# Second attention: the scale of the exps from a register of ScalarE instead of a column in SBUF

## The diff under test

ScalarE loads the value of partition 0 of the column into a register once, before the groups, and every exp names the register as its scale where it named the column. The column has the same value in all partitions. Nothing else differs.

```diff
@@ -1728,6 +1728,9 @@
                 act.wait_ge(ready, 1)
                 route.weigh(act)
 
+                exp_scale = act.alloc_register("at_exp_scale")
+                act.reg_load(exp_scale, keep["exp_scale"][0:1, 0:1].bitcast(I32))
+
                 def out_copy(g, qc):
...
-                            ev.done(act.activation(ex[:, v % NE, 0:width], so[:, v % NST, 0:width], ACT.Exp, scale=keep["exp_scale"][:, 0:1]), "ex")
+                            ev.done(act.activation(ex[:, v % NE, 0:width], so[:, v % NST, 0:width], ACT.Exp, scale=exp_scale), "ex")
```

## The program it belongs to

```python
x = L0_attn_x                                   # (4, 2048, 256)
...
xn = _layernorm(x, axis=-1)
# _L1_attn_ref(xn, ...)
q = (jnp.einsum('btc,dc->btd', x, wq) + bq).reshape(B, T, H, hd).transpose(0, 2, 1, 3)
k = (jnp.einsum('btc,dc->btd', x, wk) + bk).reshape(B, T, H, hd).transpose(0, 2, 1, 3)
v = (jnp.einsum('btc,dc->btd', x, wv) + bv).reshape(B, T, H, hd).transpose(0, 2, 1, 3)
...
q, k = _apply_rope(q, k, sin, cos)
scale = 1.0 / np.sqrt(hd)
att = jnp.einsum('bhtd,bhsd->bhts', q, k) * scale
causal = jnp.tril(jnp.ones((T, T), dtype=bool))
att = jnp.where(causal[None, None], att, -jnp.inf)
att = jax.nn.softmax(att, axis=-1)
y = jnp.einsum('bhts,bhsd->bhtd', att, v)
```

## The kernel as it stood

| | before |
|---|---|
| time, median of 3 runs | 3219.13 us (3217.91 to 3226.62) |
| span of the profiled execution | 3214.5 us |
| TensorE (PE) busy | 2893.3 us, 90% |
| VectorE (DVE) busy | 2555.0 us, 79% |
| ScalarE (ACT) busy | 2044.4 us, 64% |
| exps of the second attention (L1746) | 2304, 1336.3 us busy, 679 ns mean |
| maxima of the second attention (L1784) | 1280, 1284.5 us busy, 1060 ns mean |

### Its profile

The page is one execution under the profiler, slowest core; times in us unless marked ns, Lnnn a source line. Parts: engine busy times, 40 slices in busy tenths (PEclk is TensorE's granted clock), DMA queues, the critical chain, the costliest instruction groups (busy, mean ns, idle before and its releaser), DMA issues. The chain is left out here.

```text
span 3214.5 us, 66525 instructions
## 1 busy us (share of the span) xinstructions
PE 2893.3 (90%) x26519; PEld 1757.1 (55%) x26520; DVE 2555.0 (79%) x3560; ACT 2044.4 (64%) x3430; POOL 674.3 (21%) x1035
## 2 busy tenths in 40 slices
PE   5888888872899999999999999999899999999987
PEld 3555555550334443344344434434388888888975
DVE  4888888877899999999999999999265665666567
ACT  2555555540699999999999999999732232333234
POOL 1333333341222322000000000000132343332300
PEclk9999999985899999999999999999999999999999
DMA  2223333325223112222220122202121222212349
GB/s 76 69 86 89 88 91 93 93 86 102 51 55 54 36 24 54 54 54 53 54 53 17 43 54 54 53 22 87 52 68 34 71 80 73 68 42 70 103 150 309
DMA packets 252583, 230.21 MB, mean 72 GB/s; under 512 B 60908, under 2 KB 234988, under 8 KB 252012
## 3 DMA queue, kind: packets, MB, share of 16 engines
q1 hardware_dynamic: 235896, 192.32, 22.9%
q0 software_dynamic: 16384, 33.64, 3.3%
HBM read 124.21 MB, written 101.06 MB: 70 GB/s over the span
## 5 line engine op out<-in xcount | busy, mean ns | idle before, releaser
L1746 ACT ACTIVATE at_ex<-at_so,keep_exp_scale 128x512 f32<-128x512 f32 (+1 forms) x2304 | 1336.3, 679 | 203.6 <-PE at_so L1582 115.8
L1784 DVE TENSOR_REDUCE at_best<-at_p 128x2 f32<-128x1024 f32 (+3 forms) x1280 | 1284.5, 1060 | 111.1 <-PE at_p L1602 80.9
L1621 PE MATMUL at_so<-at_qs,at_ks 50*128 50x512 f16 (+3 forms) x2560 | 734.3, 352 | 33.0 <-ACT at_ex L1746 32.6
L1602 PE MATMUL at_p<-at_ks,at_qs 48*128 48x512 f16 (+3 forms) x2560 | 681.4, 358 | 50.6 <-DVE at_best L1784 49.4
L1692 PE MATMUL at_so<-at_ex,at_vs 128*32 128x256 f32 (+2 forms) x8704 | 697.2, 392 | 0.0
L2020 ACT ACTIVATE e_hh<-e_hb,e_b1now 128x512 fp32r<-128x512 f32 x256 | 176.4, 689 | 519.0 <-PE e_hb L1954 504.6
L1621 PEld LDWEIGHTS at_so<-at_qs,at_ks 50*128 50x128 f16 x2560 | 208.2, 93 | 517.6 <-ACT at_ex L1746 339.4
L1257 POOL DMA_INDIRECT e_xg<-s_xn,e_token x128 | 143.4, 1121 | 1359.5 <-DVE e_token L1252 1235.0
L1984 PE MATMUL e_ob<-e_w2h,e_hh 128*128 128x256 f32 x1024 | 295.3, 288 | 15.1 <-DVE e_og L2091 15.1
L1986 PE MATMUL e_ob<-e_w2h,e_hl 128*128 128x256 f32 x1024 | 291.8, 285 | 0.0
L1985 PE MATMUL e_ob<-e_w2l,e_hh 128*128 128x256 f32 x1024 | 291.7, 285 | 0.0
(11 more groups left out here) (267 smaller groups left out, 4498.6 us busy)
## 6 DMA issues: line engine op xcount, KB each, us to landing
s_v<-a_v SPq DMA_DIRECT2D x64, 256.0 KB, 3.0
s_qk<-a_part SPq DMA_DIRECT2D x128, 128.0 KB, 2.4
at_vs<-s_v SPq DMA_DIRECT2D x32, 512.0 KB, 10.3
s_eo<-at_empty SPq DMA_DIRECT2D x16, 1024.0 KB, 7.6
e_w<-w SPq DMA_DIRECT2D x16, 1024.0 KB, 7.7
f_rows<-s_eo SPq DMA_DIRECT2D x32, 512.0 KB, 8.0
at_qs<-s_qk SPq DMA_DIRECT2D x96, 128.0 KB, 4.4
at_ks<-s_qk SPq DMA_DIRECT2D x96, 128.0 KB, 7.2
```

The source lines that it names most:

```text
L1602: last = pe.matmul(out, qs[rows, buf, p, qt * P:(qt + 1) * P], ks[rows, buf, p, ch * SEG:ch * SEG + w], start=True, stop=ch != qc)
L1621: last = pe.matmul(so[:, v % NST, at:at + w], ks[rows, r, p, kt * P:(kt + 1) * P], qs[rows, r, p, q0:q0 + w], start=True, stop=not diag)
L1746: ev.done(act.activation(ex[:, v % NE, 0:width], so[:, v % NST, 0:width], ACT.Exp, scale=keep["exp_scale"][:, 0:1]), "ex")
L1784: last = dve.tensor_reduce(best[:, row:row + PAIRS * TT + 1:PAIRS * TT, ch], p1[:, at % NP1, :, to:to + w], AX, ALU.max)
```

## A guess before measuring

ScalarE's exps were taken to pace the second attention, VectorE's maxima close behind. Of 230 us shed by ScalarE, at most about 120 us could come through and 80 us was expected: 3140 us, range 3085 to 3200 us.

## On the chip

Faster: a run takes 0.83% less time than it did.

The change makes the kernel slightly faster: 3192.18 us (3189.91 to 3203.13) against 3219.97 us, medians of four runs each, a ratio of 0.9917 (95% interval 0.9901 to 0.9934), or 27.8 us less. The profiled execution took a span of 3191.1 us against 3214.5 us, 23.4 us less.

A forecast was written before the change was run, and what follows sets the result against it.

The forecast's parts named there:

- Its weight loads [...] wait 307.6 us for ScalarE to free a score bank [...] So the exp is the first limit and the maxima on VectorE the second: Second attention: weight loads wait 307.6 us for ScalarE, 92.9 us for VectorE; exps limit first, maxima close behind.
- TensorE's share is made of pipelined records: Second attention: TensorE's 95% busy share consists of pipelined records, so ScalarE at 91% was taken to pace.
- I take the exp with a register to behave like that copy: about 100 ns less each: ScalarE's 2304 exps: each behaves like a same-shape PSUM copy without a column, 594 ns against 705 ns.
- the 230 us that were to go from ScalarE's time: ScalarE's exps: about 100 ns less on each of 2304, 230 us in all, 14 us per group.
- I expect about two thirds, 80 us: Second attention: expected saving, about two thirds of at most about 120 us, as VectorE still waits now and then.
- some 120 us in which VectorE was idle: Busy stretch: VectorE idle 8 to 9%, 77.4 + 24.2 us of it waiting for TensorE's scores; caps the saving.
- The stretch: Busy stretch of the page's slices, taken as 18 x 80.4 = 1447 us.
- The other side, a register that costs more at every exp than the column did, for 3265 us: ScalarE's sequencer rereads the register at each of 2304 exps, say 20 ns more: 3265 us; slower given 0.05.

The follow-up runs named there:

- the run in which ScalarE was 56% busy: Kernel after, with half of the columns in the exps (from the second group on) and in the maxima: 3079.92 us, 0.9567 of before.
- the second column: Kernel before, with each exp also naming a column of zeros as its bias: 3319.69 us, 1.0319 of before.

## Afterwards

### Why the direction was right and the size three times too large

**Main cause.** The exps held the kernel back by only some 30 us in all, since TensorE's own stream and VectorE's maxima already set most of the pace; the rest of what the exps shed was never on the path. With the register and also half of the columns in each exp, the exps' busy time went from 1336.3 to 771.4 us, 565 us less, and the kernel took 3187.35 us, 30 us less than the kernel before. With the column left in and the maxima over half of their columns, VectorE's maxima shed 520 us, about as much, and the kernel took 3141.84 us, 79 us less. The second attention runs in 16 like groups. One took 92.9 us before and 91.6 us with the register; from there, half of the columns in the exps brought it to 91.0 us, in the maxima to 86.8 us, and in the value product of TensorE, where the clock stayed full, to 87.7 to 88.0 us.

In the long runs of full tiles, where the exps did set the pace, TensorE stood just behind. Two exps with the column took 1.14 us there, and a half step of TensorE (scores of two heads, the maxima's scores, a block of values) takes 1.11 us with the register, and still 1.11 us with the exps and the maxima both cut to half. So 0.03 us of the 0.16 us by which two exps in a row got shorter could be used. Elsewhere the exps were mostly not the limit: in 37 of the 72 pairs of exps of a group, about half of its time, they began as far apart, within 0.04 us, with the column, with the register and with half of the columns (mean of twelve groups of each trace). Over the kernel the exps' busy time fell by 153.8 us (1336.3 to 1182.5) and ScalarE's wait before them rose by 130.3 us (203.6 to 333.9): a net of 23.5 us, against 23.4 us of the span and 27.8 us of the median.

**"Its weight loads [...] wait 307.6 us for ScalarE to free a score bank [...] So the exp is the first limit and the maxima on VectorE the second": this step failed.** Of two cuts of like size, that in the maxima gave 79 us and that in the exps 30 us, so the maxima were the nearer limit. Such a wait of a weight load is the gap between two weight loads put down to the semaphore that came last, and the value matmuls (0.64 us for eight) run during it. It was 382.5 us in the kernel after, which is faster, and 0.41 us gaps of the same name stood in the run in which ScalarE was 56% busy. The score matmuls' own idle time for the exps was 32.6 us, and it fell to 6.1 us. That is near the gain of the change, but partly by luck: with the maxima over half of their columns it fell from 40.8 to 27.1 us by the register, and the kernel gained some 30 us.

**"TensorE's share is made of pipelined records": true, but by little.** From the first to the last score the stage took 1485 us before (820.7 to 2306.1 us) and 1361 us with the exps and the maxima both at half of their columns (805.2 to 2165.9 us), so TensorE's stream truly filled at most 1361 / 1485 = 92% of it, not 95%. That was still too much to leave out of the sum. The Trainium skill (Perfetto Trace Analysis, the note at its head) warns that matmul busy time is a bad metric for the distance to the roofline since matmuls are pipelined, and points to the share of peak work and to the weight loads' busy share instead. Here the weight loads were busy 40% of a stretch before and 42% in the run with both cut; the matmuls' share, off by three points, told more. The weight loads' waits, 307.6 us, were off by a factor of ten from the 30 us that the exps had to give.

**"I take the exp with a register to behave like that copy: about 100 ns less each": this held for a single exp.** Its length fell from 705 to 599 ns, and a copy of that shape takes 596. Back to back it saves a little less: four exps took 2.41 us before and 2.06 us after, and in the traces each began 0.57 us after the one ahead of it before and 0.49 us after, 80 ns less. Of the 230 us that were to go from ScalarE's time, 153.8 us of busy time went, as more exps stood alone behind a wait for scores (286 before, 442 after). The Trainium skill (ScalarE: Activation LUTs, the section What ACT_TABLE_LOAD costs) gives about 93 ns for each per-partition pointer operand, and an overlap of about 93 ns between neighbours; this case shows 106 ns for one exp alone and 80 ns in a row, and overlaps of 0.13 us with the column and 0.11 us with the register.

**"I expect about two thirds, 80 us", of some 120 us in which VectorE was idle: this step failed too.** This is the term that was mis-sized: 80 us was forecast and 27.8 us measured. The sum let VectorE's wait for scores go with the exps. But VectorE's idle time before the maxima fell from 111.1 to 95.9 us only, and to 88.5 us with the exps at half of their columns, so most of it does not hang on the exps; that it is TensorE's fixed order is likely and not shown by itself. VectorE does hold the kernel back, but in other places than the exps: with the maxima over half of the columns the kernel with the column took 3141.84 us and the one with the register 3109.42 us, so that the register is worth some 30 us with or without VectorE in the way. ScalarE came to 82.5% and not to about 77, for which the numbers given make (0.91 x 1447 - 230) / (1447 - 80) = 80%. The stretch was misread too, to no effect: 17 of the page's slices stand at 9 tenths, the twelfth to the 28th, and not 18, and from the first score to the last the stage takes 1485 us and not 1447, 8 to 9% of which is 119 to 134 us.

**The other side, a register that costs more at every exp than the column did, for 3265 us: it did not happen.** The exps took 599 ns, and copies without any column 596.

What stays open is what a shorter stream of TensorE would give to the whole kernel: with half of the value product's columns the granted clock itself fell, and the kernel took 3279.63 us. In the four groups of it at full clock 3.6 to 3.9 us of 91.6 went; over 16 groups that would be some 60 us, an estimate.

### What to carry to other kernels

Do not read the room for a shorter helper from the waits of TensorE's weight loads, which go on beside busy matmuls and are put down to whoever signalled last: 307.6 us of them stood against a gain of 28 us. The matmuls' own idle time came nearer here but is no rule either. What told was cutting the work of one engine at a time, the same kernel otherwise, and the period of a steady step, here 1.11 us of TensorE against 1.14 us of two exps. The gain of a shorter helper ends where its period meets that of the engine that it feeds, however much busy time it sheds: the second column cost 102 us, the first 28, and halving the exps after that brought nothing measurable. A scale that is the same in all partitions is cheaper in a register of ScalarE than in a column, here by 106 ns for an exp alone and 80 ns in a row; it shortens the kernel where ScalarE does set the pace.

### What the runs showed of the hardware that was not expected

- A register as the scale costs ScalarE nothing that the trace shows: an exp of 128x512 takes 599 ns, as against 705 with one column and 816 with two (a scale and a bias), and a copy without any takes 596.
- Less work for TensorE lowered its clock. With the value product cut to half of its columns the granted clock was 0.53, almost always the lower level of 1.2 GHz, from 1900 to 2000 us, and 0.66 to 1.00 in the other stretches of 100 us from 900 to 2100 us, while the kernel with the register stood at 1.00 from 1900 to 2000 us. In the records TensorE was 93 to 97% busy in the stretches before that, so the records' share did not announce it. With less to do the kernel was 2.1% slower than the one with the column: a group took 121.6 us at a granted clock of 0.50, and 87.7 to 88.0 us at 1.00. The Trainium skill (TensorE: Matmul & The Clock Gate, What's actually happening) describes the throttled state as the default, which activity releases; the direction agrees with the stretches shown.
